# Eight slots instead of four for gathered attention scores, and an earlier place for two exponentials

## The diff under test

The slots of `gathered` go from 4 to 8 (`DR`), with one semaphore each. The exponentials of tiles 30 and 31 move from behind those of tiles 28 and 29 to the front of slot 30 in ScalarE's order, ahead of two copies, and signal on a semaphore of their own, since they now end before those of 28 and 29.

```diff
-DR, XS, ES, TOPS = 4, 8, 4, 8
+DR, XS, ES, TOPS = 8, 8, 4, 8
...
+        s_elast = sem("s_elast")
...
                 if n >= 0:
                     if is_low(n):
                         eng.wait_ge(s_elow, lows(n + 1))
+                    elif is_last(n):
+                        eng.wait_ge(s_elast, lates(n + 1))
                     else:
-                        eng.wait_ge(s_e, highs(n + 1))
+                        eng.wait_ge(s_e, highs(n + 1) - lates(n + 1))
...
-                    act.activation(powers(n), scores(n), ACT.Exp, bias=column(nmax, n)).then_inc(s_e, 1)
+                    act.activation(powers(n), scores(n), ACT.Exp, bias=column(nmax, n)).then_inc(s_elast, 1)
...
                         s, t = n // TILES, n % TILES
+                        if t == TILES - 2:
+                            act_exp(act, n)
+                            act_exp(act, n + 1)
                         for k in mixing(s, t):
                             act_copy(act, k)
...
                             act_exp(act, n - 2)
                             act_exp(act, n - 1)
                         if t == TILES - 2:
-                            act_exp(act, n)
-                            act_exp(act, n + 1)
                             for k in range(n + 2, n + 6):
                                 if k < tiles:
                                     act_exp(act, k)
```

## The computation

```python
dots = jnp.einsum('bhid,bhjd->bhij', q, k) * SCALE
dots = jnp.einsum('bhij,hk->bkij', dots, pre)
dots = jnp.where(causal[None, None], neg, dots)
vk = jax.lax.top_k(dots, TOPK)[0][..., -1:]        # TOPK = 64
dots = jnp.where(dots < vk, neg, dots)
attn = jax.nn.softmax(dots, axis=-1)
attn = jnp.einsum('bhij,hk->bkij', attn, post)
out = jnp.einsum('bhij,bhjd->bhid', attn, v)
```

## The kernel as it stood

| What | Value |
|---|---|
| Time, median of 3 runs | 4722.99 us (4717.73 to 4729.4) |
| Profiled execution: its time, its span | 4738.23 us, 4736.5 us |
| Busy share of the span: PE, DVE, ACT, POOL | 82%, 80%, 47%, 54% |
| One step (1908.50 to 2022.50 us, 114 us): PE, DVE, ACT, POOL busy | 94.67, 107.56, 58.42, 75.88 us |
| Granted TensorE clock in that step | 0.78 |

### Its profile

One profiled execution on the slowest core, in us unless ns is written; L12 is line 12 of the kernel. 1 busy time (PEld: TensorE's weight loads), 2 busy tenths in 40 slices (PEclk: granted clock), 3 DMA queues, 4 the chain that ended last, 5 costly groups with the idle time before them and its releaser, 6 DMA issues. The chain is left out here.

```text
span 4736.5 us, 90236 instructions
## 1 busy us (share of the span) xinstructions
PE 3889.7 (82%) x22026; PEld 2768.8 (58%) x22026; DVE 3808.6 (80%) x22176; ACT 2206.3 (47%) x7588; POOL 2568.9 (54%) x4937
## 2 busy tenths in 40 slices
PE   5888888888888888888888888888888579888688
PEld 3555555555555555555555655555555457656477
DVE  4899999999999999999999999999999432456522
ACT  2555555555555555555555555555555233323142
POOL 2666666666666666666666666666666321011210
PEclk8777777787787788777777777778887679877699
DMA  2111111111111111111111111111111100000000
GB/s 77 25 28 27 25 27 26 26 26 25 25 25 27 27 28 25 25 27 27 26 25 25 25 25 25 26 26 28 27 27 26 44 1 1 1 1 1 1 1 19
DMA packets 176316, 110.29 MB, mean 23 GB/s; under 512 B 74418, under 2 KB 172852, under 8 KB 175796
## 3 DMA queue, kind: packets, MB, share of 16 engines
q1 hardware_dynamic: 175796, 104.51, 12.7%
HBM read 16.39 MB, written 2.10 MB: 4 GB/s over the span
## 5 line engine op out<-in xcount | busy, mean ns | idle before, releaser
L736 DVE MATCH_REPLACE8 left<-top,left 128x112 f32<-128x112 f32 (+17 forms) x5408 | 1410.9, 267 | 0.0
L750 DVE MAX8 top<-left 128x8 f32<-128x112 f32 (+18 forms) x5600 | 1370.2, 284 | 3.4
L666 ACT COPY pT<-bank 128x128 f32<-128x128 f32 (+11 forms) x1536 | 346.3, 265 | 920.8 <-PE bank L594 912.4
L587 PE MATMUL bank<-gathered,pre 128*128 128x40 f32 (+31 forms) x2048 | 572.2, 401 | 177.3 <-DMA gathered<-dots 161.1
L594 PE MATMUL bank<-spost,e 128*128 128x128 f32 (+15 forms) x2816 | 589.6, 346 | 119.6 <-POOL spost L856 119.6
L594 PEld LDWEIGHTS bank<-spost,e 128*128 128x128 f32 (+15 forms) x2816 | 398.5, 198 | 319.6 <-POOL spost L856 145.2
L587 PEld LDWEIGHTS bank<-gathered,pre 128*128 128x128 f32 x2048 | 395.1, 233 | 301.3 <-DMA gathered<-dots 213.5
L854 POOL TENSOR_TENSOR rtotal<-total,minus_one 128x2 f32<-128x2 f32 x512 | 375.5, 733 | 359.2 <-ACT e L651 182.1
L839 POOL TENSOR_SCALAR below<-mixed,top 128x136 f32<-128x136 f32 (+8 forms) x576 | 568.4, 998 | 0.2 <-DVE top L750 0.2
L856 POOL TENSOR_SCALAR spost<-post,rtotal 128x128 f32<-128x128 f32 x1024 | 402.7, 404 | 109.5 <-PE bank L594 63.2
L832 POOL TENSOR_TENSOR mixed<-mixed,causal 128x8 f32<-128x8 f32 x640 | 134.6, 219 | 560.6 <-ACT mixed L643 554.2
(11 more groups left out here) (208 smaller groups left out, 7272.7 us busy)
## 6 DMA issues: line engine op xcount, KB each, us to landing
gathered<-dots SPq DMA_DIRECT2D x32, 144.0 KB
gathered<-dots SPq DMA_DIRECT2D x32, 140.0 KB
gathered<-dots SPq DMA_DIRECT2D x32, 136.0 KB
gathered<-dots SPq DMA_DIRECT2D x32, 132.0 KB
v<-in_mem_v SPq DMA_DIRECT2D x32, 128.0 KB, 4.0
gathered<-dots SPq DMA_DIRECT2D x32, 128.0 KB
ew<-in_ew SPq DMA_DIRECT2D x16, 256.0 KB, 5.6
gathered<-dots SPq DMA_DIRECT2D x32, 124.0 KB
```

What stands on the lines that cost most here:

```text
L587: nc.tensor.matmul(mix_bank[k % 2][:, 0:w], pre[:, now[n // TILES], :], gathered[:, k % DR, 0:w], start=True, stop=True).then_inc(s_mix, 1)
L666: last = act.copy(pT[half][k][rows, :, at:at + ROWS], post_bank[n % 2][rows, k * P:(k + 1) * P].rearrange("p (h i) -> p h i", i=ROWS))
L736: at[n] = link(dve.match_replace(to, top[:, n % TOPS, r - 8:r], remaining(n, r - 8), TAKEN))
L750: found = dve.max(top[:, n % TOPS, r:r + 8], remaining(n, r))
```

## Measured

Run time went down by 2.4%.

With the change the kernel takes 4612.96 us (median of 4 runs, 4590.87 to 4631.76), against 4726.07 us for the kernel before; the ratio is 0.9756, 95% interval 0.9731 to 0.978. Four later runs of the same kernel gave a median of 4586.76 us, ratio 0.9705 (0.9674 to 0.9736). The difference between the two medians goes with TensorE's granted clock: 0.793 to 0.805 in the first four runs, 0.800 to 0.812 in the later ones.

The account below looks back on a forecast made before the run. The ring of TensorE, ScalarE and GpSimd was taken to set the period; 4.2 us a step gained from gathers less 0.7 us for the order, 31 times, gave 109 us off 4723, about 4614; predicted 4610 us, 4540 to 4690.

Parts of the forecast that it names:

- a remainder: VectorE's 224.8 us wait at step ends for the last pair's exponentials: claimed to be left over, not setting the period.
- the ring of TensorE, ScalarE and GpSimd: In the attention, these three engines, each waiting for the one before it, were claimed to set the step's period.
- VectorE's side: Claim that VectorE hardly ever holds the other engines; GpSimd's threshold work waits 0.2 us in all for it.
- the gathers' term: TensorE's wait for gathers, 161.1 us or 5.2 us a step: four fifths gone with eight slots, 4.2 us a step.
- The cost of the order: ScalarE's exponentials of pair 28, 29 end 0.75 us later a step, GpSimd and TensorE waiting behind; summed as 0.7 us.
- the step that failed: The 0.75 us a step charged for more ScalarE work ahead of the exponentials of pair 28, 29.
- The sum: Over 31 steps: 4.2 - 0.7 = 3.5 us a step, 109 us off 4723, about 4614 us.
- The firm part: At the step's end, the new order lets VectorE on about 1.9 us sooner, which only makes slack of VectorE's.
- The risk of the clock: TensorE's clock, 0.78 in the step read, may fall as it gets busier; half may be lost, 4670 us.

## Looking back

### Why the prediction was right, and where it was not

**What sets the period.** The prediction took VectorE's wait at the end of each step (224.8 us in 31 waits) for a remainder and the ring of TensorE, ScalarE and GpSimd for the limit, since GpSimd's threshold work waited 0.2 us in all for VectorE. VectorE's side of this held. With 143.9 us of VectorE's work left out of the kernel before (half of the rounds for the last pair of each step), the time was the same (ratio 1.0004, 0.9988 to 1.002); with the same work left out of the kernel after it took 4584.23 us, beside 4586.76 us. That TensorE's wait for gathers is part of what sets the period is shown by three, four and eight slots, below. Which of TensorE, ScalarE and GpSimd holds the others beyond that wait is not shown: no run took work from one of them. The Trainium skill, "Perfetto Trace Analysis", section "Identifying the Most-Contended Engine", says to take the engine with the highest occupancy as the most contended and to optimize it first. For TensorE it names MFU (the matmul work done as a share of the peak) and the busy share of the weight loads instead; the weight loads are busy 65.41 of the 114 us of a step. By occupancy in a step it is VectorE, 107.56 of 114 us, and here the measurement decides against it: nothing that was taken from VectorE moved the time, before the change or after it. What waits, and for whom, told the limit; how busy an engine is did not.

**The main cause.** The 113.1 us (4726.07 to 4612.96 us, ratio 0.9756) come from the eight slots: TensorE waited 161.1 us for gathers and waits 51.5 us now, since the gathers of six tiles that are mixed in a row no longer wait for a free slot. With the slots alone the kernel took 4599.1 us (0.9709, 0.9676 to 0.9741), with both parts on the same chip 4586.76 us (0.9705), with the order alone 4720.84 us (0.9978, 0.996 to 0.9995). With three slots and the old order it took 4788.52 us, against 4721.18 us with four beside it, and the wait was 215.0 us. The Trainium skill, "Perfetto Trace Analysis", section "Optimization Strategy", says that the same gap repeating on an engine that should be saturated can mean that there is no room for the next tile to be allocated. The trace agrees: before, the products of six tiles mixed in a row had gaps of 1.97 and 0.38 us in the step shown, and with four more slots they had none.

**The size of the gathers' term.** The prediction took four fifths of TensorE's 161.1 us of waiting for gathers as gone, 4.2 us a step; 109.6 us went, 68%, or 3.5 us a step. What stays is mostly the first tiles of the next step, whose scores are written just ahead of their gathers, 1.96 us in the step shown. At equal clock a microsecond of this wait was worth about one of time: of the kernel before and the kernel after one run each had a granted clock of 0.800, and they are 104.0 us apart, 0.95 us for each of the 109.6. The 1.16 us from four slots to eight with the old order hold the clock's part too.

**The cost of the order, the step that failed.** The prediction charged the new order 0.75 us a step, 23 us in all, since the exponentials of tiles 28 and 29 have 0.94 us more work ahead of them. It priced them by ScalarE's work alone; but they also wait for GpSimd's cut of these tiles, and what stands ahead of them costs only what reaches beyond the end of that cut. With four slots some of it does: with the order alone the second exponential started 0.83 us behind the end of the cut, mean of 31 steps, and 0.08 us before, though the kernel was not slower. With eight slots nothing does: ScalarE comes to this place early, stood 28.8 us for the cut with the slots alone and 11.0 us with both, and the second exponential started 0.03 us behind the cut in either order. The prediction read the delay from a step in which the gathers still held ScalarE up, and used it for steps in which they do not. It also left out that VectorE's multiplication of the last pair lengthens what GpSimd does beside it: moved away from GpSimd's two scalings, these took 0.72 us instead of 1.04 us.

**The sum.** 109 us were forecast and 113.1 us measured, of which about 9 us go with the clock (104.0 us at equal clock). The forecast was 130 us for the gathers less 22 us for the order; the runs showed 109.6 us of wait gone at a little under one for one, and nothing paid for the order. So the sum had 26 us too much for the gathers, took off 22 us for an order that cost nothing, and lacked 9 us that go with the clock; that the total came so close is luck. The firm part was VectorE's side, that letting it through 1.9 us sooner only makes slack.

**The risk of the clock.** The prediction named the risk that TensorE's clock falls as the engine gets busier. Its busy share rose from 82% to 83%, and the clock rose: 0.790 to 0.800 in 19 runs of the kernel before, 0.793 to 0.812 in the runs of the kernel after. At equal clock the change is worth a little less than the medians say: 4712.31 and 4608.27 us at 0.800, a difference of 104.0 us. Straight lines through the 19 runs before and the 8 after give 103 us at 0.800, an estimate. Why the clock rose is not shown.

### What to carry to other kernels

A wait of the busiest engine can be a remainder. Ask whether anybody ever waits for that engine: if nobody does, take some of its work away in an experiment, and if its wait grows by what it no longer does, look for the ring of the others and shorten that. Here a wait for a DMA inside such a ring was worth about its full length (0.95 us of time for each microsecond at equal clock from four slots to eight, 1.07 to 1.26 from four to three). So a few more buffers can pay where the consumer takes tiles in bursts longer than the number of buffers, six tiles against four slots here; whether six slots would have done was not measured. A reordering is to be costed on the schedule as it will be after the other half of the change, and against what the moved instruction's neighbours wait for anyway.

### What the runs showed of the hardware that was not expected

**Two instructions with two inputs each, on VectorE and GpSimd at the same time.** VectorE's multiplication of the last pair had a median of 511 ns before and 1005 ns after, at the same shapes. In the timeline of VectorE after the change

```profile
1937.73 1.01 DVE L773 SCALAR_TENSOR_TENSOR e<-mixed,top,e 128x280 f32<-128x280 f32 x1 [2.69 <-ACT e L657]
...
1938.67 1.01 DVE L773 SCALAR_TENSOR_TENSOR e<-mixed,top,e 128x288 f32<-128x288 f32 x1
```

it runs beside this work of GpSimd:

```profile
1937.68 1.68 POOL L848 TENSOR_TENSOR mixed<-mixed,below 128x264 f32<-128x264 f32 x2
```

Before, at 2023.65 us, GpSimd was at its 128x2 work and the instruction took 0.51 us. The second of the two ran at 2024.08 us beside GpSimd's scaling of 128x128, also took 0.51 us, and there it was GpSimd's pair of scalings that took longer, 1.04 us against 0.72 us. In the run with the slots alone the pair took 1.03 to 1.05 us in 30 of the 31 steps, and 0.73 us in the one step in which VectorE's multiplication began after it (at 1613.10 us). So either side can pay. The order moves the two on top of each other: with the slots alone the median is 510 ns, with both again 1005 ns. That is 64 times 0.49 us, 32 of the 38 us that VectorE is busy longer. On VectorE it costs nothing, as VectorE waits anyway. GpSimd's cut of 128x272 beside it grew as well, from 762 ns in the mean to 969 ns, which takes back part of what its scaling gained. The Trainium skill, "SBUF — State Buffer", section "Who interferes with whom", says that a VectorE instruction with two SBUF inputs contends with a GpSimd instruction that reads SBUF; the trace agrees, with 1.01 us against 0.51 us.

**The time of one and the same kernel goes with the clock.** Of 19 runs of the kernel before, the one with the lowest mean granted clock of TensorE, 0.790, took 4737.61 us and the one with the highest, 0.800, took 4712.31 us: 25.3 us, or 0.5%, for a hundredth. Differences of that size between two medians need the clock beside them.
